# Spread maxima, GpSimd normalisation and residual, folded LayerNorm shift, two low parts on VectorE

### What is the reference?

```python
tp = (silu(time_emb) @ Wt + bt)[:, None, :]
shift_msa, scale_msa, gate_msa, shift_mlp, scale_mlp, gate_mlp = jnp.split(tp, 6, axis=-1)
h = layernorm(x, g1, be1)
h = h * (1.0 + scale_msa) + shift_msa
qkv = (h @ Wqkv + bqkv).reshape(B, L, 3, H, HD)
q, k, v = jnp.moveaxis(qkv, 2, 0)
attn = softmax(jnp.einsum('blhd,bmhd->bhlm', q, k) * HD ** -0.5, axis=-1)
out = jnp.einsum('bhlm,bmhd->blhd', attn, v).reshape(B, L, D)
x = x + gate_msa * (out @ Wproj + bproj)
```

### Which lines change?

- The eight reductions for maxima of a head go one to each step, two steps ahead of before (`SM_AHEAD`), and one reduction writes the negated maximum as bfloat16; the separate scaling operation goes, and 1/64 moves into the identity that makes the row.
- The sum of the two halves of a head's output and its multiplication by the inverse sum go from VectorE to GpSimd, and so does the addition of the residual; VectorE keeps the reciprocal and the gate product.
- The low part of pair 3 of each head goes from GpSimd to VectorE.
- The LayerNorm shift is no longer added to the normalised x: the prologue multiplies it with Wqkv (48 more float32 matmuls) and it enters the QKV biases and the value row. ScalarE then makes one copy of a transposed chunk instead of two. The normalisation of x goes from VectorE to ScalarE.

```diff
-DVE_PAIRS = (7,)
+DVE_PAIRS = (3, 7)
-SM_AT = ((0, 1), (2,), (3,), (4,), (5,), (6,), (7,), ())
-ROW_AT = 7
+SM_AHEAD = 2
+ROW_AT = 8 - SM_AHEAD
...
+            for n, u in att_units[:U_PROJ]:
+                pe.wait_ge(stage_in[n], 16)
+                for m in range(KC):
+                    for kc in range(KC):
+                        mm = nc.tensor.matmul(fold[:, KC * u + m, :], stage[n][:, kc, m * P:(m + 1) * P],
+                                              t["ln_b"][:, 0, kc, 0:NB], start=(kc == 0), stop=(kc == KC - 1))
+                mm.then_inc(unit_used, 1)
...
+    def max_step(h, r, last):
+
+        n, i = divmod(8 * h + r + 8 + SM_AHEAD, 8)
+        return (n, i) if n < H or not last else None
...
             def row_of_maxima(b, h):
                 e = h % 2
-                pe.wait_ge(max_done, b * H + h + 1)
+                pe.wait_ge(sm_free, b * (GPB * H) + GPB * h + GPB + 1)
...
-                                              neg_max[:, e, i:i + 1], t["ident16"][:], start=True, stop=True)
+                                              neg_max[:, e, i:i + 1], t["ident_row"][:], start=True, stop=True)
...
-                    act.wait_ge(bg_lo, b * NSP + s + 1)
-                    high_of_x(s, bg_hi, src, h_hi[task[1]][:, task[2], :], **norm_args(task[2]))
+                    high(bg_hi, [(src, h_hi[task[1]][:, task[2], :])], **norm_args(task[2]))
...
+            def normalise(b, h, half):
+
+                n = 2 * h + half
+                pool.wait_ge(raw_done, b * (2 * H) + n + 2)
+                nc.gpsimd.tensor_tensor(o_sum[half][:], raw[half][:, :, HD:2 * HD], raw[half][:, :, 0:HD],
+                                        ALU.add).then_inc(sum_done, 1)
...
+                nc.gpsimd.tensor_tensor(o_rows[:, TG * half:TG * (half + 1), h * HD:(h + 1) * HD], o_sum[half][:],
+                                        inv_l[half][:].unsqueeze(2).to_broadcast([P, TG, HD]),
+                                        ALU.mult).then_inc(o_ready, 1)
...
+                        if r == 1 and h:
+                            normalise(b, h - 1, 0)
+                        if r == 5 and h:
+                            normalise(b, h - 1, 1)
+                        if r in DVE_PAIRS:
+                            continue
                         pool.wait_ge(exp_done, b * (16 * H) + 16 * h + 2 * r + 4)
...
-                nc.vector.tensor_reduce(row_max[:, e, i:i + 1], s_max[(SM_USES * h + i) % 2][:], mybir.AxisListType.XY,
-                                        ALU.max).then_inc(sm_free, 1)
-                if i == GPB - 1:
-                    dve.wait_ge(sm_free, b * (GPB * H) + GPB * h + GPB + 1)
-                    nc.vector.tensor_scalar(neg_max[:, e, :], row_max[:, e, :], -1.0 / M_UNIT, None,
-                                            ALU.mult).then_inc(max_done, 1)
+                nc.vector.tensor_reduce(neg_max[:, e, i:i + 1], s_max[(SM_USES * h + i) % 2][:], AX_XY, ALU.max,
+                                        negate=True).then_inc(sm_free, 1)
```

More of the change, by code:

```diff
@@ L28 @@
 U8 = mybir.dt.uint8
+AX_XY = mybir.AxisListType.XY
 ALU = mybir.AluOpType
@@ L71 @@
 RING = 4
-R32 = 2
+LO_SEED = 2
+X1_SEED = 2
 LAG = 3
-DVE_PAIRS = (7,)
+DVE_PAIRS = (3, 7)
 SM_USES = GPB + 1
-SM_AT = ((0, 1), (2,), (3,), (4,), (5,), (6,), (7,), ())
-ROW_AT = 7
+SM_AHEAD = 2
+ROW_AT = 8 - SM_AHEAD
 POOL_PAIRS = tuple(r for r in range(8) if r not in DVE_PAIRS)
@@ L102, in prologue @@
     p_bv = ctx.enter_context(nc.psum_tensor("p_bv", [P, D], F32))
+    p_fold = ctx.enter_context(nc.psum_tensor("p_fold", [P, D], F32))
+    fold = p_fold[:, 0:3 * KC * NB].rearrange("p (c b) -> p c b", b=NB)
     pg = [ctx.enter_context(nc.psum_tensor(f"p_gate{i}", [P, D], F32)) for i in range(2)]
@@ L109, in prologue @@
     vec_step = sem("vec_step")
+    shift_ready = sem("shift_ready")
     gate_read = sem("gate_read")
@@ L114, in prologue @@
     lo_done = sem("lo_done")
-    bv_rep = sem("bv_rep")
-    turns = [("att", U_PROJ)] + [("ada", u) for u in range(3)] + [("att", u) for u in range(U_PROJ)] + \
+    bv_ready = sem("bv_ready")
+    turns = [("ada", u) for u in range(3)] + [("att", u) for u in range(N_ATT_UNITS)] + \
             [("ada", u) for u in range(3, 12)]
     att_units = [(n, u) for n, (kind, u) in enumerate(turns) if kind == "att"]
-    ada_units = [(n, u) for n, (kind, u) in enumerate(turns) if kind == "ada"]
+    first_late = 3 + N_ATT_UNITS
     with nc.Block() as block:
@@ L162, in _, with adaptive @@
         def _(pe):
[L164 to L170, removed]
+            def adaptive(n, unit):
                 site, part = divmod(unit, 3)
@@ L187, in _ @@
                 mm.then_inc(unit_used, 1)
+            pe.wait_ge(sil_done, 1)
+            for n in range(3):
+                adaptive(n, n)
+            pe.wait_ge(shift_ready, 1)
+            for n, u in att_units[:U_PROJ]:
[5 more added lines that the diff above has]
+                mm.then_inc(unit_used, 1)
+            n = att_units[U_PROJ][0]
+            pe.wait_ge(bv_ready, 1)
+            pe.wait_ge(stage_in[n], 16)
+            for kc in range(KC):
+                mm = nc.tensor.matmul(p_bv[0:NB, :], bv4[:, kc, :], stage[n][:, kc, :], start=(kc == 0), stop=(kc == KC - 1))
+            mm.then_inc(unit_used, 1)
+            for n in range(first_late, len(turns)):
+                adaptive(n, n - N_ATT_UNITS)
         @block.vector
@@ L204, in _, with vectors @@
             cols = t["cols"]
[L205 to L217, removed]
+            def vectors(site):
                 then(nc.vector.tensor_tensor(
@@ L235, in _ @@
                                         ALU.mult).then_inc(gate_read, 1)
-                if site == 0:
-                    for n, u in att_units[1:]:
-                        low_of_unit(n, u)
+            dve.wait_ge(small_in, 80)
+            nc.vector.tensor_scalar(t["ident_row"][:], t["ident"][:], 1.0 / M_UNIT, None, ALU.mult)
+            nc.vector.tensor_copy(t["mask"][:], mask_u8[:])
+            then(nc.vector.tensor_tensor(rows4[:, R_OUT + 2, :], rows4[:, R_OUT + 2, :], rows4[:, R_BWD, :], ALU.add))
+            for a in (t["ln_a"], t["ln_b"]):
+                then(nc.vector.memset(a[:], 1.0))
+            dve.wait_ge(unit_used, 3)
+            vectors(0)
+            nc.vector.memset(one_plus[:, 2, 0, 0:1], 0.0).then_inc(shift_ready, 1)
+            for n, u in att_units[:U_PROJ]:
+                low_of_unit(n, u)
+            dve.wait_ge(unit_used, 6)
+            nc.vector.tensor_tensor(t["qk_bias"][:], fold[:, 0:2 * KC, :],
+                                    cols[:, C_QK:C_QK + 2 * KC].unsqueeze(2).to_broadcast([P, 2 * KC, NB]), ALU.add)
+            nc.vector.tensor_tensor(bv4[:], fold[:, 2 * KC:3 * KC, :],
+                                    cols[:, C_V:C_V + KC].unsqueeze(2).to_broadcast([P, KC, NB]), ALU.add).then_inc(bv_ready, 1)
+            low_of_unit(*att_units[U_PROJ])
+            dve.wait_ge(unit_used, 7)
+            then(nc.vector.tensor_tensor(rows4[:, R_OUT, :], p_bv[0:NB, :], rows4[:, R_OUT, :], ALU.add))
+            gate_rows(0)
+            for site in range(1, 4):
+                dve.wait_ge(unit_used, 7 + 3 * site)
+                vectors(site)
+                gate_rows(site)
 def attention(nc, ctx, t, dram):
@@ L262, in attention @@
     rstd = sb("rstd", [P, NT, TG], F32)
+    mean_rstd = sb("mean_rstd", [P, NT, TG], F32)
+    shift = sb("shift", [P, NT, TG], F32)
     h_hi = [sb(f"h_hi{u}", [P, KC, TILE], F16) for u in range(NT)]
     h_lo = [sb(f"h_lo{u}", [P, KC, TILE], BF16) for u in range(NT)]
-    r32 = [sb(f"r32_{i}", [P, TILE], F32) for i in range(R32)]
     qk_hi = sb("qk_hi", [P, 2 * KC, L], F16)
@@ L282, in attention @@
     waited = sb("waited", [P, 1], F32)
-    ln_ab = sb("ln_ab_att", [P, 2, KC], F32)
+    ln_a = sb("ln_a_att", [P, KC], F32)
+    qk_bias = sb("qk_bias_att", [P, 2 * KC], F32)
     s_max = [ctx.enter_context(nc.psum_tensor(f"s_max{i}", [P, 2, TILE], F32)) for i in range(2)]
@@ L330, in attention @@
     rstd_done = sem("rstd_done")
+    mean_done = sem("mean_done")
+    shift_done = sem("shift_done")
     x_ready = sem("x_ready")
@@ L430, in window @@
             def window(b, last):
-                wait(bg_lo, b * NSP + R32)
+                wait(bg_lo, b * NSP + LO_SEED)
                 load_gate(b)
@@ L445, in window @@
                         if h + NST - 1 == H:
-                            wait(bg_lo, b * NSP + sp_at["qk", KC, 1] + 1 + R32)
+                            wait(bg_lo, b * NSP + sp_at["qk", KC, 1] + 1 + LO_SEED)
                         load_stacks(h + NST - 1)
@@ L453, in window @@
                     for n in {1: (0, 1, 2), 2: (3,)}.get(h, ()):
-                        wait(x1_ready, b * 8 + n + 1)
+                        wait(x1_ready, b * 8 + n + 1 + X1_SEED)
                         store_x1(b, n)
@@ L478, in _ @@
             for n in range(8):
-                sp.wait_ge(x1_ready, NB * 8 + n + 1)
```

(112 more changed lines are left out.)

47 lines of the change are left out of this document (17 added, 30 removed).

### What does the profiler show before the change?

How to read it: one execution, slowest core, us unless ns; L and a number is a source line. 1 busy time by engine, 2 the same in 40 slices (tenths; PEclk the granted TensorE clock), 3 DMA queues, 4 the chain that set the end, 5 groups by cost and what they waited for, 6 DMA issues and landing times. The chain is left out here.

```text
span 3048.6 us, 52825 instructions
## 1 busy us (share of the span) xinstructions
PE 2722.6 (89%) x19896; PEld 1424.0 (47%) x19896; DVE 2005.6 (66%) x2726; ACT 1080.1 (35%) x1847; POOL 1140.7 (37%) x664
## 2 busy tenths in 40 slices
PE   8588889778988789887776999999999999999997
PEld 6344455444554445544343444444444444444443
DVE  2449888898888888888885746544555336534554
ACT  1234655555555655645452421211122111211111
POOL 0126656666667666766672111100211012100210
PEclk7788989999899989988887999999999999999999
DMA  6021000210012000120003410010001000110001
GB/s 251 2 78 62 17 22 19 88 46 22 17 60 70 24 22 17 52 77 22 22 1 136 148 56 7 35 35 1 8 8 61 3 1 8 35 35 1 8 8 62
DMA packets 48827, 125.47 MB, mean 41 GB/s; under 512 B 9224, under 2 KB 9352, under 8 KB 43164
## 3 DMA queue, kind: packets, MB, share of 16 engines
q1 hardware_dynamic: 48576, 122.02, 12.3%
HBM read 75.70 MB, written 21.05 MB: 32 GB/s over the span
## 5 line engine op out<-in xcount | busy, mean ns | idle before, releaser
L810 POOL TENSOR_TENSOR p_lo<-p 128x1024 f16<-128x1024 f32 x448 | 857.2, 1928 | 578.9 <-ACT p L743 578.3
L743 ACT ACTIVATE p<-s_exp 128x512 f32<-128x512 f32 x1024 | 558.0, 599 | 418.3 <-PE s_exp L583 412.0
L889 DVE TENSOR_REDUCE row_max<-s_max 128x1 f32<-128x1024 f32 x512 | 607.1, 1213 | 106.0 <-PE s_max L562 105.5
L1217 ACT ACTIVATE fr<-hid,cols 128x512 f32<-128x512 f32 x256 | 176.1, 688 | 967.2 <-PE hid L1167 965.4
L1300 DVE CAST a_hi<-fr 128x512 f16<-128x512 f32 x256 | 122.1, 477 | 567.1 <-ACT fr L1217 564.7
L1268 POOL TENSOR_TENSOR frstd<-fvar_eps,minus_half 128x4 f32<-128x4 f32 x25 | 25.6, 1023 | 1077.2 <-DVE fvar_eps L1330 1077.2
L562 PE MATMUL s_max<-k_st,q_st 96*128 96x512 f16 x1024 | 346.0, 423 | 66.7 <-DVE row_max L889 46.9
L1167 PE MATMUL hid<-fh_hi,wf_hi 128*128 128x512 f16 x1024 | 389.2, 380 | 6.6 <-DVE fh_lo L1302 6.6
L1167 PE MATMUL hid<-fh_lo,wf_hi 128*128 128x512 bf16 x1024 | 389.1, 380 | 0.0
L1167 PE MATMUL hid<-fh_hi,wf_lo 128*128 128x512 f16 x1024 | 389.1, 380 | 0.0
L1182 PE MATMUL acc<-wf_hi,a_hi 128*128 128x512 f16 x1024 | 388.1, 379 | 0.0
(11 more groups left out here) (155 smaller groups left out, 3543.9 us busy)
## 6 DMA issues: line engine op xcount, KB each, us to landing
stage<-in_ada SPq DMA_DIRECT2D x12, 1024.0 KB, 8.5
xr<-in_x SPq DMA_DIRECT2D x40, 256.0 KB, 4.0
x_dram<-xr SPq DMA_DIRECT2D x40, 256.0 KB, 2.4
fx<-x_dram SPq DMA_DIRECT2D x10, 1024.0 KB, 4.8
fgates<-in_w SPq DMA_DIRECT2D x10, 1024.0 KB, 4.9
xt<-in_x SPq DMA_DIRECT2D x8, 1024.0 KB, 11.2
q_st<-qk_hi SPq DMA_DIRECT2D x128, 64.0 KB, 2.0
k_st<-qk_hi SPq DMA_DIRECT2D x128, 64.0 KB, 2.0
```

Of the source, the lines that this page charges most:

```text
L743: nc.scalar.activation(p32[r % RING][:, i % 2, :], s_exp[i % 2][:], ACT.Exp, scale=SCALE).then_inc(exp_done, 1)
L810: nc.gpsimd.tensor_tensor(p_lo[r % RING][:].rearrange("p c n -> p (c n)"), flat, flat.bitcast(BF16)[:, 1::2], ALU.subtract).then_inc(lo_po ...
L889: nc.vector.tensor_reduce(row_max[:, e, i:i + 1], s_max[(SM_USES * h + i) % 2][:], mybir.AxisListType.XY, ALU.max).then_inc(sm_free, 1)
L1217: nc.scalar.activation(r32[n % 4][:], src, func, bias=bias, scale=scale).then_inc(r32_full, 1)
```

### What were the times without the change?

| what | value |
| --- | --- |
| time, median of 3 | 3048.27 us |
| profiled execution: its own time | 3050.44 us |
| profiled execution: span | 3048.6 us, mean granted TensorE clock 0.932 |
| busy TensorE / VectorE / ScalarE / GpSimd | 89% / 66% / 35% / 37% of the span |
| exponentials of the attention, first start to last start | 208.0 to 1594.2 us |

### Faster or slower?

The edit saved 4.2% of the run time.

The changed kernel takes 2919.67 us (median of 4, 2916.65 to 2922.70), against 3048.26 us before: ratio 0.9578, 95% interval 0.9561 to 0.9594, or 128.6 us less.

The account below looks back on a forecast made before the run. It took TensorE to set the attention's pace, stopping mostly for VectorE. Sum: 3048 - 110 - 20 + 20 + 16, about 2954 us, lowered to 2942 us for shorter smaller waits; range 2875 to 3005 us.

Parts of the forecast that it names:

- 110 us on the wait for the row of maxima: Attention: TensorE's 1.7 us a head before the row nearly all goes, over 64 heads about 110 us saved.
- keeps up more easily: Attention, VectorE: loses scaling and two 1.08 us products with sums per head, gains one 1.47 us low part; no separate saving.
- the four small GpSimd operations: Attention, GpSimd: at most 1.58 us each, so GpSimd needs 19.5 us a head, under the 22.4 us pace.
- Its case for a slower kernel: Attention: small operations ahead of GpSimd's low parts hold TensorE 1.5 us twice a head, 192 us; slower by over 0.2%: 0.09.
- 20 us for transposes that wait less: Transposes waiting for the split of x: 14.2 us halves, about 7 us in each of three windows, 20 us saved.
- 20 us for late low parts and the end of the attention: Attention and its end: 20 us added for late low parts and bias and residual additions sharing one queue.
- 16 us for the prologue: Prologue: 48 more matmuls, 96 records, add 16 us on an engine nearly full there.
- A faster pace also shortens smaller waits: Smaller waits, place not named: they shorten with the pace, taking the forecast from about 2954 to 2942 us.

### Why the prediction came near the time with the wrong cause

The main cause of the gain is one part of the change: the sum and the product that normalise a head's output left VectorE for GpSimd. With that part alone the kernel takes 2864.6 us, 183.5 us less than before; the whole change takes 2919.7. Of what that part gains, about 101 us are idle time of TensorE in the attention, and about 80 us come from its matmuls, which took less at a mean granted clock of 0.97 than at 0.91; why the clock was higher was not tested.

Why it is worth so much: on VectorE the two operations took 0.25 and 0.29 us at least, but 0.85 and 1.27 us on the mean, up to 2.0 us, because the long ones ended only after the operation that GpSimd was running, by 0.14 to 0.15 us in all 160 long instances. Of their 271 us on VectorE 201 were such waiting, if the shortest duration of each is taken for the work. The Trainium skill, page "SBUF — State Buffer", section "Who interferes with whom", says that a VectorE operation with two SBUF inputs contends with a GpSimd operation that reads SBUF, and one with at most one SBUF input, outside the two-port modes, does not. The traces agree: statistics and reciprocals, with one input, put in at the same places, kept their duration within 30 ns in 128 instances each. One input alone is no safeguard, though: the scaling of the maxima, with one input of eight elements per partition, took 0.17 us at least, 1.08 us in the median and 1.70 us at most, and its 42 long instances of 64 all ended 0.02 to 0.03 us after an operation of GpSimd.

The waits of the sum and the product stood in the queue that also holds the eight reductions of the next head, whose slots TensorE needs back, and the scaling before the row. Three runs on the kernel with normalisation and residual on GpSimd (2875.1 us) show what counted. Two VectorE operations of 0.27 and 0.29 us at the old places cost nothing (2875.3). Two of 0.93 and 0.95 us, which never wait for GpSimd, cost 105 us. The sum and the product themselves, put back into scratch, cost 202. So it was not the work of the two operations but the time they hold VectorE's queue, most of it waiting. On GpSimd, in the kernel with that part alone, they take 0.46 and 0.40 us in the median. Why 275 us of waiting operations cost about twice as much as 241 us of long ones was not settled.

The prediction point by point:

- It forecast 2942 us, between 2875 and 3005; 2919.7 was measured. Direction and size hold, but the terms behind them do not; that the sum came within 22 us is luck, as errors in both directions cancelled.
- It put 110 us on the wait for the row of maxima, as the share of the removed scaling and the earlier last reduction. This is the step that failed. The wait did go, from 107.0 to 6.6 us, but for another reason: the new maxima alone brought 24 us and left 75.2 us of that wait, and with the old maxima put back into the changed kernel the wait was only 16.5 us and the kernel faster than with the new, 2896.8 us. There the scaling stood in its old place and took 1.00 us in the median, against 1.08 before, so its own duration was not what TensorE waited for. Nor did the change give the last reduction more lead over the row: by the code it moved from step six to step five, and the row from step seven to step six. A trace names the operation that came last, not what had made its queue late.
- It noted that VectorE sheds the sums and the products and "keeps up more easily", and gave that no term. It was the largest one: 183.5 us.
- It bounded the four small GpSimd operations by an addition on four times the elements, 1.58 us each. They took 0.62 and 0.40 us on the mean, so they left GpSimd more room than allowed. Its case for a slower kernel, low parts that hold TensorE for 192 us and a time near 3126 us, did not come: that wait is 46.5 us in all.
- 20 us for transposes that wait less, since ScalarE reads a chunk once: not there, 23.6 us before and 25.3 after.
- 20 us for late low parts and the end of the attention: the wait for GpSimd's low parts rose by 42 us; the end did not change, 45.7 and 44.9 us. The wait for ScalarE's copy of the row, 31.6 us, had no term.
- 16 us for the prologue: the new matmuls took 17.2 us, and the first exponential starts 11.0 us later.
- "A faster pace also shortens smaller waits" was priced at 12 us. The wait for reductions fell by 44 us, that for gate products by 17.6 us to nothing, and TensorE's own records took 48 us less at the higher granted clock. They cover what the other terms lost.

What the whole change gives away against its best part, 55 us, is made up so: the residual on GpSimd costs 10.5 us (2875.1 against 2864.6); the low part of pair 3 on VectorE and the folded shift, with the normalisation of x on ScalarE, together 21.7 us (2896.8 against 2875.1), of which the first exponential's later start, 223.3 against 208.7 us, is 14.6; the new maxima 22.9 us (2919.7 against 2896.8). With `SM_AHEAD` of one instead of two, the new maxima cost nothing (2892.0 us). Pair 3 and the shift were not tried apart, and why the larger lead costs was not found.

### What carries over to other kernels?

Before pricing an operation that leaves an engine, look at its shortest, median and longest duration, not at its mean alone: where a 0.25 us operation takes up to 2 us, find the operation of the other engine at whose end it ends, and price the wait in the queue behind it. When a wait names a producer, ask what stands ahead of that producer in its queue; taking out the last operation may leave the wait nearly as it was. Test each part of a bundled change by itself: here one part was worth more than all of them together.

### What was not expected of the hardware?

- A reciprocal of 128x128 float32 on VectorE took 0.92 to 0.96 us, where statistics over as many elements took 0.26 to 0.30.
- A sum of 128x128 took 0.45 us at best on GpSimd and 0.25 us at best on VectorE; the move paid all the same, since VectorE's real mean was 0.85 us. The Trainium skill, page "Perfetto Trace Analysis", section "Optimizing Scalar/DVE Operations", warns that moving operations between these two engines "might not help", as they share a read port; in this kernel the move of the sum and the product was worth 183.5 us.
